# Softmax denominators of all segments in one PSUM bank, other segment sizes, and sums of exponentials on VectorE and GpSimd

## The edit

The denominators of all five segments go into one bank: segment s adds its pairs with a weight of five columns (`pick`) into row s of each group, so nothing is copied out or transposed at the end of a segment, and one copy and one transpose at the end bring all of them; VectorE then joins them in the tail. The segments are 4, 6, 13, 18 and 24 tiles (before 2, 10, 12, 17, 24), with other shares on ScalarE, other leads, row tiles and cuts of the pieces. The first load of entities, from which the t values and biases come, has 41 tiles and the second 24 (before 24 and 41); the second is worked on at tile 28 (before 20). The biases and the s row are made after the first guard's codes. Pairs 1 and 6 of the fourth segment and 0, 2, 4 and 5 of the last are added by transfers, pair 1 of the last by VectorE, pairs 6 and 8 of it by GpSimd (three adds of 128x1024 between its DMA issues). The six sums are added up by TensorE at the end (before three). The slot of a pair is the one longest unused.

```diff
-SEGMENTS = [2, 10, 12, 17, 24]
-ON_ACT = [0.34, 1, 0.67, 0.75, 0.6]
-LEADS = [1, 3, 6, 5]
-ROW_TILES = [2, 3, 4, 3, 6]
-T_TILES = [0, 24]
-T_AT = [0, 20]
+SEGMENTS = [4, 6, 13, 18, 24]
+ON_ACT = [0.8, 0.9, 1, 0.67, 0.4]
+LEADS = [2, 1, 6, 5]
+ROW_TILES = [4, 4, 6, 6, 2]
+T_TILES = [0, 41]
+T_AT = [0, 28]
 T_BLOCK = 16
...
-JOIN_AT = 10
-ENT_SUM_AT = 59
+JOIN_AT = 7
+ENT_SUM_AT = 62
...
 LAG = 2
-ADDED_PAIRS = [0, 1, 2, 3, 4, 7, 8]
-ACCUMULATORS = 3
-LATE_PAIRS = 4
+ADDED_PAIRS = [[], [], [], [1, 6], [0, 2, 4, 5]]
+ACCUMULATORS = [0, 0, 0, 2, 2]
+LATE_PAIRS = [0, 0, 0, 0, 4]
+SUMMED_PAIRS = [[], [], [], [], [1]]
+SUM_LAG = 4
+POOLED_PAIRS = [[], [], [], [], [6, 8]]
+PACE = [1, 1, 3, 1, 1]
...
-            PAIR.append(pairs + i // 2)
-            SLOT.append(SLOT_PAIR[PAIR[-1]] * 2 + i % 2)
-        pairs += -(-SEGMENTS[s] // 2)
+        for i in range(0, SEGMENTS[s], 2):
+            at = min(range(RING // 2 + LATE_PAIRS[s]), key=lambda q: last_in.get(q, -1))
+            BEFORE.append(last_in.get(at))
+            last_in[at] = pairs
+            for j in range(min(2, SEGMENTS[s] - i)):
+                PAIR.append(pairs)
+                SLOT.append(at * 2 + j)
+            pairs += 1
     cuts = sorted(set(range(0, KT + 1, CHUNK)) | set(FIRST) | set(CUTS))
     PIECES = list(zip(cuts, cuts[1:]))
     PIECE_OF = [next(q for q, (at, end) in enumerate(PIECES) if at <= k < end) for k in range(KT)]
...
             for q, (at, end) in enumerate(PIECES):
                 c, i = at // CHUNK, at % CHUNK
                 pool.dma_start(mask[:, at:end, :], adj[c, :, i:i + end - at, :]).then_inc(adj_in[q], 16)
+            def add_probs(k):
+
+                pool.wait_ge(probs_made, k + 1)
+                to = p_sums[SUM_OF[k]]
+                if TURN[k] == 0:
+                    pool.dma_start(to, probs_of(k)).then_inc(den_added[SUM_OF[k]], 16)
+                else:
+
+                    pool.wait_ge(den_added[SUM_OF[k]], 16 * TURN[k])
+                    pool.dma_start(to, probs_of(k), accum_op=ALU.add).then_inc(den_added[SUM_OF[k]], 16)
+
+            def sum_on_pool(k):
+
+                if k == FIRST_POOLED[SEG[k]]:
+                    return
+                pool.wait_ge(probs_made, k + 1)
+                to, before = p_sums[SUM_OF[k]], p_sums[SUM_OF[k]]
+                if PAIR[k] == PAIR[FIRST_POOLED[SEG[k]]]:
+                    before = probs_of(k - 1)
+                elif POOL_SUMS_MADE[k] > 1:
+                    pool.wait_ge(pooled, POOL_SUMS_MADE[k] - 1)
+                nc.gpsimd.tensor_tensor(to, before, probs_of(k), ALU.add).then_inc(pooled, 1)
+
+            for k in ADDED:
+                if SEG[k] < S - 1:
+                    add_probs(k)
             pool.wait_ge(beta_made, S)
             ent_tiles_left = list(range(CHUNK, KT, CHUNK))
-            for n, k in enumerate(ADDED):
-                pool.wait_ge(probs_made, k + 1)
-                to = p_sums[n % ACCUMULATORS]
-                if n < ACCUMULATORS:
-                    pool.dma_start(to, probs_of(k)).then_inc(den_added[n % ACCUMULATORS], 16)
-                else:
-
-                    pool.wait_ge(den_added[n % ACCUMULATORS], 16 * (n // ACCUMULATORS))
-                    pool.dma_start(to, probs_of(k), accum_op=ALU.add).then_inc(den_added[n % ACCUMULATORS], 16)
-                if ent_tiles_left:
-                    sum_tiles(ent_tiles_left.pop(0))
+            for k in sorted(ADDED + POOLED):
+                if SEG[k] == S - 1:
+                    if k in POOLED:
+                        sum_on_pool(k)
+                    else:
+                        add_probs(k)
+                        if ent_tiles_left:
+                            sum_tiles(ent_tiles_left.pop(0))
             for k in ent_tiles_left:
                 sum_tiles(k)
...
 
-            def evict_den(s):
-
-                act.wait_ge(probs_used, PAIR[FIRST[s + 1] - 1] + 1)
-                if s > 0:
...
                 act.wait_ge(sums_turned, s + 1)
                 nc.scalar.activation(num_seg[:, s].rearrange("p (h c) f -> p c h f", h=HALVES),
-                                     z[:, slot, 0].rearrange("p (c h f) -> p c h f", c=CB, h=HALVES), ACT.Copy)
-                nc.scalar.activation(den_parts[:, s].rearrange("p (c q) -> p c q", c=CB),
-                                     z[:, slot, 1].rearrange("p (c q w) -> p c q w", c=CB, q=4)[:, :, :, 0], ACT.Copy
+                                     z[:, slot, 0].rearrange("p (c h f) -> p c h f", c=CB, h=HALVES), ACT.Copy
                                      ).then_inc(sums_kept, 1)
...
                 for q in pair:
                     for half in range(HALVES):
                         at = (SLOT[q] % 2 * HALVES + half) * P // 4
-                        mm = pe.matmul(acc_den[at:at + 1, :], ones[:, 0:1], probs_of(q)[:, half_cols(half)],
-                                       start=(PAIR[q] == FIRST_ADDED_UP[s]), stop=True, skip_group_check=True)
+                        mm = pe.matmul(acc_den[at:at + S, :], pick[:, s, :], probs_of(q)[:, half_cols(half)],
+                                       start=(PAIR[q] == 0), stop=True, skip_group_check=True)
                 mm.then_inc(probs_used, 1)
 
             def add_up_sums():
 
-                for q in range(ACCUMULATORS):
-                    pe.wait_ge(den_added[q], 16 * len(ADDED[q::ACCUMULATORS]))
+                for q, s in enumerate(SUM_SEG):
+                    if q < ADDING_SUMS:
+                        pe.wait_ge(den_added[q], 16 * TURNS[q])
+                    elif q >= POOL_SUMS:
+                        pe.wait_ge(pooled, POOL_SUMS_MADE[max(k for k in POOLED if SEG[k] == s)])
+                    else:
+                        pe.wait_ge(summed, SUMS_MADE[max(k for k in SUMMED if SEG[k] == s)])
                     for half in range(HALVES):
                         at = (q % 2 * HALVES + half) * P // 4
-                        pe.matmul(acc_den[at:at + 1, :], ones[:, 0:1], p_sums[q][:, half_cols(half)],
+                        pe.matmul(acc_den[at:at + S, :], pick[:, s, :], p_sums[q][:, half_cols(half)],
                                   start=False, stop=True, skip_group_check=True)
 
-            def turn_den(s, slot):
-
-                pe.wait_ge(den_evicted, s + 1)
+            def turn_den(slot):
+
+                pe.wait_ge(den_evicted, 1)
                 for c in range(CB):
                     mm = pe.matmul(z[:, slot, 1, c * P:(c + 1) * P], den_sb[:, c * P:(c + 1) * P], ident[:],
                                    start=(c == 0), stop=(c == CB - 1), is_transpose=True)
-                if s + 1 == S:
-                    mm.then_inc(last_den_turned, 1)
+                mm.then_inc(last_den_turned, 1)
 
             def turn_acc(s, slot):
...
-                        turn_den(S - 1, (len(USES) - 1) % Z_SLOTS)
+                        turn_den((len(USES) - 1) % Z_SLOTS)
                         weigh(KT - 1)
                 elif kind != S8:
                     wait_slot_free(pe, u)
                     if kind == LARGEST:
                         turn_largest(q, slot)
+                        if q == 0:
...
             nc.vector.memset(ones[:], 1.0).then_inc(dve_consts, 1)
             nc.vector.memset(ones_bf[:], 1.0)
+            nc.vector.memset(pick[:], 0.0)
             nc.vector.memset(beta_row[:], 0.0).then_inc(dve_consts, 1)
             dve.wait_ge(dve_consts, 2)
             dve.wait_ge(setup_pe, 1)
             nc.vector.tensor_copy(w_t[:], aux[:, 0:F]).then_inc(w_turned, 1)
             dve.wait_ge(pool_consts, 2)
+            nc.vector.memset(pick[:].rearrange("p a b -> p (a b)")[:, 0:S * S:S + 1], 1.0)
             nc.vector.tensor_copy(ident_bf[:], ident[:])
             nc.vector.tensor_scalar(floor_col[:], ident[:, GUARD_ROW:GUARD_ROW + 1], NO_ENTITY, FLOOR, ALU.mult, ALU.add)
             nc.vector.tensor_scalar(score_weights[:], ident[:], 1.0, None, ALU.mult).then_inc(s_step, 1)
...
-            dve.wait_ge(s_step, 3)
-            nc.vector.tensor_reduce(s_col[:], s_products, AX_X, ALU.add).then_inc(s_step, 1)
-            dve.wait_ge(s_step, 4)
-            nc.vector.tensor_scalar(s8_col[:], s_col[:], 1.0 - ALPHA, None, ALU.mult).then_inc(s_made, 1)
-            nc.vector.tensor_scalar(s8_stretched[:], s_col[:], STRETCH * (1.0 - ALPHA), None, ALU.mult).then_inc(s_step, 1)
             find_w(0)
 
+            def find_s():
+
+                dve.wait_ge(s_step, 3)
+                nc.vector.tensor_reduce(s_col[:], s_products, AX_X, ALU.add).then_inc(s_step, 1)
+                dve.wait_ge(s_step, 4)
+                nc.vector.tensor_scalar(s8_col[:], s_col[:], 1.0 - ALPHA, None, ALU.mult).then_inc(s_made, 1)
+                nc.vector.tensor_scalar(s8_stretched[:], s_col[:], STRETCH * (1.0 - ALPHA), None, ALU.mult).then_inc(s_step, 1)
+                shift_s(0)
+
             def find_code(k):
 
                 dve.wait_ge(adj_in[PIECE_OF[k]], 16)
...
```

(124 more changed lines are left out.)

38 lines of the change are left out of this document (15 added, 23 removed).

## What the kernel has to compute

```python
Wh, We = item_embs @ W, entity_embs @ W                    # 8192 x 64, 8192 x 64
scores = (Wh @ a1)[:, None] + (We @ a2)[None, :]            # 8192 x 8192
e = where(scores > 0, scores, 0.2 * scores)
e = where(adj > 0, e, -9e15)
attention = softmax(e, axis=1)
h_prime = attention @ entity_embs + item_embs
x = layernorm(x + elu(h_prime), axis=-1)
```

## Baseline

| | |
|---|---|
| time, median of 3 (lowest to highest) | 201.59 us (201.22 to 201.69) |
| the profiled execution: time, span of its slowest core | 200.64 us, 199.1 us |
| spans of the eight cores | 196.7 to 199.1 us |
| busy: PE, DVE, ACT, POOL | 151.5, 129.9, 136.0, 32.8 us |
| PE busy in 0 to 40 us, 40 to 120, 120 to 180 | 11.1, 74.2, 58.2 us |
| idle of PE waiting for a segment's folded maximum (`largest`) | 14.3 us, 5 times, longest 8.8 |
| adjacency pieces of 1280 KB, issue to landing (median of 8) | 76.2 us |
| first load of entities, 768 KB, issue to landing | 7.6 us |
| adding transfers `mask<-mask`, issue to landing (median of 10) | 4.9 us |

### Its profile

How to read it: one execution, slowest core, us unless ns; L and a number is a source line. 1 busy time by engine, 2 the same in 40 slices (tenths; PEclk the granted TensorE clock), 3 DMA queues, 4 the chain that set the end, 5 groups by cost and what they waited for, 6 DMA issues and landing times.

```text
span 199.1 us, 2870 instructions; the slowest of 8 cores (196.7 to 199.1 us)
## 1 busy us (share of the span) xinstructions
PE 151.5 (76%) x785; PEld 39.2 (20%) x785; DVE 129.9 (65%) x255; ACT 136.0 (68%) x144; POOL 32.8 (16%) x51
## 2 busy tenths in 40 slices
PE   1405340289997699969999999899999989999700
PEld 0104100211312122312213212221133212222200
DVE  3296679648997897978948695731224494760494
ACT  2003124278897988767999998779899999994210
POOL 7940000000000000000000000000587733600000
PEclk9999999999999999999999999999999999999975
DMA  4999999999999999999999500000579994990001
GB/s 61 200 168 174 163 173 229 222 175 174 184 165 180 173 164 179 178 177 166 186 169 175 106 0 0 0 2 11 211 194 188 195 199 87 193 208 5 3 0 54
DMA packets 5738, 27.34 MB, mean 137 GB/s; under 512 B 892, under 2 KB 986, under 8 KB 4442
## 3 DMA queue, kind: packets, MB, share of 16 engines
q0 software_dynamic: 4752, 24.38, 68.2%
q1 hardware_dynamic: 826, 2.77, 5.6%
q10 hardware_dynamic: 144, 0.00, 0.0%
HBM read 36.49 MB, written 0.26 MB: 185 GB/s over the span
## 4 chain that ended last, share of the span: by engine, by line
PE 45%; DMA 21%; DVE 18%; issue 10%; ACT 2%; POOL 2%; DVEq 1%; another core or an unknown queue 0%; ACTq 0%; POOLq 0%
DMA mask<-adj 21%; PE acc L597 20%; PE z L577 11%; PE acc_den L613 8%; DVE largest L784 4%; DVE mask L768 3%; POOL mask L383 2%; DVE t_raw L716 2%; DVE largest L712 2%; PE z L583 1%; ACT probs L419 1%; DVE largest L792 1%; PE z L549 1%; PE z L630 1%; PE acc_den L623 1%
## 5 line engine op out<-in xcount | busy, mean ns | idle before, releaser
L412 ACT ACTIVATE z<-s_row,t 128x1024 f32<-128x1024 f32 x48 | 53.5, 1114 | 9.1 <-DVE t_max L804 6.0
L597 PE MATMUL acc<-probs,ent_sb 128*64 128x512 f32 x204 | 54.7, 624 | 0.2 <-ACT probs L422 0.2
L419 ACT ACTIVATE probs<-z,t 128x1024 f32<-128x1024 f32 x39 | 42.9, 1108 | 10.0 <-PE z L577 5.8
L577 PE MATMUL z<-mask,score_weights 128*128 128x512 bf16 x130 | 39.4, 396 | 4.4 <-ACT beta_row L435 3.8
L768 DVE TENSOR_SCALAR mask<-mask,w_col 128x1024 bf16<-128x1024 bf16 x65 | 28.9, 481 | 10.1 <-DMA mask<-adj 9.6
L784 DVE TENSOR_TENSOR largest<-largest,mask 128x2048 bf16<-128x2048 bf16 (+1 forms) x24 | 28.7, 1197 | 0.7 <-DVE mask L768 0.5
L613 PE MATMUL acc_den<-probs,ones 128*1 128x512 f32 x188 | 25.8, 591 | 0.0
L826 DVE SCALAR_TENSOR_TENSOR probs<-s_row,t_neg,z 128x1024 f32<-128x1024 f32 x12 | 15.3, 1278 | 15.0 <-PE z L577 15.0
L390 POOL DMA_DIRECT2D mask<-mask x3 | 1.7, 556 | 129.2 <-ACT mask L419 127.8
L422 ACT ACTIVATE probs<-probs,t_col 128x1024 f32<-128x1024 f32 x12 | 13.7, 1145 | 6.5 <-DVE probs L826 6.5
L577 PEld LDWEIGHTS z<-mask,score_weights 128*128 128x128 bf16 x130 | 8.7, 98 | 42.2 <-issue 40.0
(11 more groups left out here) (116 smaller groups left out, 118.1 us busy)
## 6 DMA issues: line engine op xcount, KB each, us to landing
mask<-adj POOLq DMA_DIRECT2D x8, 1280.0 KB, 76.2
mask<-mask POOLq DMA_DIRECT2D x10, 512.0 KB, 4.9
mask<-adj POOLq DMA_DIRECT2D x4, 768.0 KB, 35.7
mask<-probs POOLq DMA_DIRECT2D x4, 512.0 KB, 7.4
mask<-adj POOLq DMA_DIRECT2D x3, 512.0 KB, 25.5
ent_sb<-ent SPq DMA_DIRECT2D x1, 1312.0 KB, 15.3
mask<-adj POOLq DMA_DIRECT2D x1, 1024.0 KB, 76.4
ent_sb<-ent SPq DMA_DIRECT2D x1, 768.0 KB, 7.6
```

Source lines behind the costliest of these rows:

```text
L412: nc.scalar.activation(scores(u % Z_SLOTS), s8_row[:], ACT.Relu, bias=t_8[:, k:k + 1]).then_inc(relu_made, 1)
L419: ins = nc.scalar.activation(probs_of(k), scores(slot), ACT.Exp, bias=t_2[:, k:k + 1])
L577: mm = pe.matmul(z[:, slot, half], score_weights[:], mask[:, k, half_cols(half)], start=not BY_ACT[k], stop=True, skip_group_check=True)
L597: mm = pe.matmul(acc[half * F:(half + 1) * F, :], ent_sb[:, k, :], probs_of(k)[:, half_cols(half)], start=(k == FIRST[s]), stop=(k == FIRS ...
```

## A guess before measuring

TensorE was taken to bound the kernel from 41 us, waiting before that for guards that hang on the entity load and VectorE. Terms -0.8 - 2.6 - 2.2 + 1.6 + 1.7 + 0.4 = -1.9 us gave 199.7 us, range 195.5 to 203.5.

## Measured

New time over old: 1.0246, so slower.

The changed kernel takes 206.72 us (median of 4, 205.66 to 207.42) where the kernel before takes 201.63: a ratio of 1.0246, 95% interval 1.022 to 1.0272. It is slower by 5.1 us. The profiled execution took 207.42 us, the longest of the four; that of the kernel before took 200.64 us, so the two profiles lie further apart (6.8 us) than the medians.

The account below looks back on a forecast made before the run.

Parts of the forecast that it names:

- The one bank saves TensorE four transposes: On TensorE: four transposes of the denominators go, at 0.66 us each, -2.6 us.
- Two more pairs off TensorE: On TensorE: two more pairs are added elsewhere, at 1.1 us each, -2.2 us.
- three more sums: On TensorE: three more sums cost about half a pair each, +1.6 us.
- four more guards by matmul: On TensorE: four more tiles take their guard by a matmul, 0.42 us each, +1.7 us.
- First score near 34 us: At the start: loading 41 entity tiles first delays the first score from 24.28 us to near 34 us.
- Third segment's scores at 62.5 us: Third segment, from VectorE's steps: scores at about 62.5 us, ten tiles behind, against 67.4 and twelve; about 0.8 us gained.
- The tail: At the end, on the path: the denominators' chain grows by one small step and wider ones, +0.4 us.
- The rival: Fourth segment's adding transfers land behind the last adjacency piece, near 115 us, costing 4 us: 204 us; slower overall 0.28.

Follow-up runs that it names:

- the bank alone: The changed kernel's program with all numbers of the kernel before (segments, entity loads, added pairs; no adds on VectorE or GpSimd): 201.26 us, 0.9977 to the kernel before.

## Afterwards

### Why the prediction was wrong

The forecast was 199.7 us (195.5 to 203.5), faster with a chance of 0.60; measured were 206.7, against 201.6 before.

The main cause of the loss is a step that the prediction did not have. GpSimd's adds of two pairs stand in its program ahead of the last four entity sums, and wait for late exponentials. TensorE, which needs those sums three tiles before the end, stands 2.3 us for them on every core. With nothing changed but the order of sums and adds, the kernel took 203.70 us instead of 206.72. The last stage, from the last segment's guard to the end, shrank from between 71.3 and 73.1 us to between 68.5 and 68.6, against 68.1 before. With GpSimd's adds left out altogether it took 203.85 us. The prediction priced the adds as two pairs off TensorE and forgot that they share an engine, and its order, with work that TensorE waits for.

The wait also costs more than its length. Behind it six cores show a granted clock of 0.66 to 0.76 from 180 to 185 us, and a last stage of 72.9 to 73.1 us; the two cores that stay at 1.00, with the same wait, have 71.3 and 71.4. So the lower level (1.2 instead of 2.4 GHz) costs 1.6 us there, after an idle stretch of 2.3 us on a TensorE that had been busy. The Trainium skill, "TensorE: Matmul & The Clock Gate", part 1, says that idleness takes the clock to half and that where the change falls differs from run to run. The trace agrees: entity matmul 2.04 against 1.10 us, on some cores and not on others.

With the order put right the time is 203.70 us, still outside the range, so the sum was wrong without that step too. Each line is the difference of two kernels that were run; the first three are from one session, and the kernel before took 201.69 us there and 201.63 beside the changed kernel:

| step | forecast, us | measured, us |
|---|---|---|
| the one bank, with the later s row and the longer tail | -2.2 | -0.4 (201.69 to 201.26) |
| segments, loads, leads, more guards by matmul | +0.9 | +2.7 (201.26 to 203.93) |
| other pairs off TensorE, more sums, later entity matmul | -0.6 | -0.2 (203.93 to 203.70) |
| GpSimd's sums behind its adds | not in the sum | +3.0 (203.70 to 206.72) |

The steps one by one:

- *The one bank saves TensorE four transposes, 2.6 us off the sum.* The size was about right (3.3 us of transposes fell to 0.7), its worth was not. With the bank alone the kernel took 201.26 us, 0.4 less than before, and the last guard was no earlier (130.0 us, before 129.2). Three of the four transposes lie ahead of it. What TensorE gained up to the first guard was gone at the second, where it waits about 9 us for VectorE's maximum. Behind the third guard five of eight cores worked at the lower clock near 70 us and took 0.7 to 0.9 us longer to the last guard than the other three.
- *Two more pairs off TensorE, -2.2; three more sums, +1.6; four more guards by matmul, +1.7.* The sums cost about 1.4 us (24 matmuls in 2.76 us, before 12, ten of them in 1.46) and the guards 2.3. The new sharing of the pairs brought the last guard 2.3 us forward (130.9 us against 133.2) and made the last stage 1.8 us longer. Taking both of GpSimd's pairs back onto TensorE cost only 0.8 us of the last stage.
- *First score near 34 us.* Right: 33.25, though by parts that offset each other. The products started at 12.79 us, not at 14.5, and took 2.8 us longer, not 2.6. The wait for the guard's row, which was not in the working, is 3.02 us, before 0.99.
- *Third segment's scores at 62.5 us with ten tiles behind, where twelve were behind at 67.4; a gain of 0.8 us.* Wrong at both ends. In the kernel before, 67.4 us is the end of the guard's spread; the first score of that segment comes later:

```profile
69.25 0.59 PE L577 MATMUL z<-mask,score_weights 128*128 128x512 bf16 x2 [1.83 <-ACT beta_row L435]
```

  In the changed kernel it comes at 66.49 us. That is 2.8 us earlier with two tiles fewer behind, at 2.1 us a tile 1.4 us behind and not ahead. I chained VectorE's steps and not TensorE's. VectorE was ready early, with the maximum folded at 55.8 us. TensorE, whose first score came 9 us later than before, takes that turn only one tile before the segment, at 61.84 us, and then stands through the guard's chain (2.50 and 0.99 us). In the median of the cores the third guard comes at 64.1 us, before 66.3: with the two tiles missing it is 2.0 us behind, and the last guard is late by the same. With the turn taken three tiles early instead of one, and the sums first, the kernel was 0.7 us above the kernel before and not 2.0 (203.06 us against 202.39).
- *The tail, +0.4.* Right: from the denominators' first step on VectorE to the product with `inv_den` it is 1.66 us, before 1.23.
- *The rival: new transfers behind the adjacency pieces, 204 us.* It did not happen. The first is issued at 108.62 us; the four from 100 to 130 us land in 6.5 us (median), and TensorE waits for no exponential on their account. The time was beyond that rival's for another reason.

What is left with the entity sums first, 2.0 us, is in the last guard (median 130.9 us, before 129.2). Over the cores of the changed kernel, the last guard comes 110.1 to 112.7 us after the t minimum, whatever the start is, and that figure goes with the granted clock between 40 and 80 us: 110.1 and 110.2 at 0.96, 111.4 to 111.6 at 0.91, 112.6 and 112.7 at 0.87. In the kernel before no core shows the lower clock there, and it is 116.3 us in the median. In the changed kernel six cores show it between 45 and 52 us, behind the wait for the second guard's row, and all eight between 63 and 73 us, behind that for the third. So the start, 6.6 us later in the median, passes through, 4.7 us of it are made up by the new segments and the pairs taken off TensorE, and the lower clock adds up to 2.5 us. This is read from the cores, not made by a run. A first load of 23 tiles gave an earlier start but brought the products back in front of the third guard, and took 205.01 us (202.39 before). How the 2 us divide among load, segments and leads stays open; only the early turn of the third maximum gained part of them, some 1.2 us by the ratios to the kernel before.

### What to carry to other kernels

Before work goes to an engine "with time to spare", read its program in order: what stands behind the new work, who waits for it, and what the new work itself waits for. Put what is ready and wanted ahead of what waits. Count a saving only in the stage where that engine sets the pace: four transposes off TensorE, three of them ahead of a guard that waits for VectorE, were worth 0.4 us with all that came with them. And for each hand-over, follow the engine that takes the step as well as the one that makes it ready, since the place in the taker's program can be later than both.

### What the runs showed of the hardware that was not expected

- A wait of 2.3 us on a busy TensorE lowered the clock on six of eight cores, for 1.6 us more of lost time; the same wait left two cores alone (granted clock 1.00 from 180 to 185 us).
- The two stretches of core 0 and core 2 of the changed kernel, 180 to 185 us (busy us of each engine with counts, then the granted clock, the DMA share and GB/s):

```profile
180.00:185.00 5.00, 5.00 (x14) 1.31 (x14) 2.79 (x8) 1.17 (x2) 0.00 (x0) 0.70 0.00 0
...
180.00:185.00 5.00, 5.00 (x46) 1.12 (x42) 2.07 (x6) 1.30 (x2) 0.00 (x0) 1.00 0.00 0
```

  TensorE counts as fully busy in both, so the busy share alone does not show the lower clock. (The two stretches hold other work, so their counts of 14 and 46 matmuls do not measure it; the same work does, with 2.04 against 1.10 us for the entity matmul and 1.69 against 1.03 us for four scores.)
- A wait of the same length lowered the clock in one kernel and not in another. In the kernel before, TensorE stood 1.83 us ahead of the third segment's first score, and all eight cores stayed at 1.00. With the bank alone the wait was 1.82 to 1.83 us, and five of eight cores showed 0.50 near 70 us.
- GpSimd took 2.4 to 2.7 us for an add of 128x1024 f32; the 128x320 adds took 0.9 to 1.4.
